# Twelve expert slabs started from a table of their own between the last streams' routing, and the weight folds moved to earlier steps

## The edit

It makes a table for 12 full slabs out of the first six streams (places known in step 12), loads their rows and weights during steps 14 to 19, and ends the step loops early (19 steps on VectorE, 20 on TensorE and ScalarE). What is left of the routing of the last four streams, and the table of the other 144 slabs, is put between the finishing operations of the first 12 slabs. GpSimd scatters all streams as before and stores the first 12 slabs after the last scatter; their results have buffers of their own. The folds run two a step in steps 10 to 13: ScalarE builds a matrix for each expert (gain on the diagonal plus the fold term), TensorE multiplies it with the weights, and ScalarE copies the result over them, where VectorE combined them before. The slab transposes have one PSUM bank instead of two. Total slabs stay 156. The buffers over the residual are moved; that part, and the rest of the tables, is left out here.

```diff
     EACH = 12
     SLABS = (TOKENS + PAIRS * (SLAB - 1)) // SLAB
     SLABS += -SLABS % EACH
+
+    EARLY = 5
+    assert ((EARLY + 1) * 8 * P - PAIRS * (SLAB - 1)) // SLAB >= EACH
     FAR = 1 << 20
...
-        HALF = [P, SLABS - P]
-        psT = [psum[:, j, 0:4 * HALF[j]].rearrange("p (v j) -> p v j", v=4) for j in range(2)]
+        HALF = [P, SLABS - EACH - P]
+        psE = psum[:, 6, TILES * NE:TILES * NE + 3 * EACH].rearrange("p (v j) -> p v j", v=3)
+        psT = [psum[:, 6, 0:4 * HALF[j]].rearrange("p (v j) -> p v j", v=4) for j in range(2)]
...
-        psX = [psum[:, j, 0:SLAB] for j in range(2)]
+        psX = psum[:, 0, 0:SLAB]
         psH = [by_tile(psum[:, 2 + j, :], HC) for j in range(4)]
-        psY = [psum[:, 6 + j, 0:D] for j in range(2)]
+        psY = [psum[:, j, 0:D] for j in (1, 7)]
...
+        DVE_SLOTS, PE_SLOTS, ACT_SLOTS = STREAMS + X3_LAG, STREAMS + ROWS_LAG, STREAMS + ROWS_LAG
         def not_first(i):
             return not isinstance(i, int) or i > 0
 
 
-        FOLD_FROM = STREAMS - 3
+        FOLD_FROM = 10
+
+        TABLE_FROM = EARLY + PLACE_LAG
...
             for j in range(AWAY):
                 s = HELD + j
+                if j == 5:
+
+                    sp.wait_ge(x3_ready, 5)
+                    sp.dma_start(w1_all[:, :, 0:H], E_W1.rearrange("e p h -> p e h")).then_inc(experts_in[0], 16)
+                    sp.dma_start(w1_all[:, :, H:WB], E_b2.partition_broadcast(P)).then_inc(pads_b2_in, 16)
+                    sp.wait_ge(x3_ready, 6)
+                    sp.dma_start(b1_rows, E_b1).then_inc(experts_in[2], 16)
                 sp.wait_ge(adj_away[j], 16)
                 sp.wait_ge(mix_psum, s - HELD + 1)
                 sp.dma_start(adjT[late_slot(s)].rearrange("p t d -> p (t d)"), adjT_dram[j]).then_inc(adj_back[j], 16)
 
-
-            sp.wait_ge(x3_ready, 5)
-            sp.dma_start(w1_all[:, :, 0:H], E_W1.rearrange("e p h -> p e h")).then_inc(experts_in[0], 16)
-            sp.dma_start(w1_all[:, :, H:WB], E_b2.partition_broadcast(P)).then_inc(experts_in[2], 16)
-            sp.wait_ge(x3_ready, 7)
-            sp.dma_start(b1_rows, E_b1).then_inc(experts_in[3], 16)
-            sp.wait_ge(x3_ready, 14)
+            sp.wait_ge(x3_ready, 11)
...
             def load_rows(n):
-                if n >= EACH:
-                    m = n - EACH
-                    sp.wait_ge(y_stored[m % 4], 16 * (m // 4 + 1))
+                m = n - EACH
+                if n >= 2 * EACH:
+                    sp.wait_ge(y_stored[m % 4], 16 * (m // 4 - 1 + m % 4 // 3))
+                elif n >= EACH:
+                    sp.wait_ge(y_ready, m + 1)
                 at = sp.value_load(slab_row[0:1, n:n + 1], min_val=0, max_val=PAIRS * REGION)
                 sp.dma_start(rows_in[n % EACH], sorted_rows[bass.ds(at, SLAB), :]).then_inc(slab_in[n % EACH], 16)
 
-            def load_weights(u):
-                if u >= 8:
-
-                    sp.wait_ge(y_biased, u - 7)
-                weights(sp, u)
+            def load_weights(n):
+                for u in (2 * n, 2 * n + 1):
+                    if u >= 8:
+
+                        sp.wait_ge(y_biased, u - 7)
+                    weights(sp, u)
+
+
+            sp.wait_ge(tables_ready, 1)
+            for h in range(2):
+                sp.wait_ge(scattered[h], 16 * (EARLY + 1) * TILES // 2)
+            sp.wait_ge(mix_psum, 13)
+            for n in range(FIRST_ROWS):
+                load_rows(n)
+            sp.wait_ge(w1_scaled, NE)
+            sp.wait_ge(pads_b2_in, 16 * 3)
+            for n in range(4):
+                load_weights(n)
+            sp.wait_ge(x3_ready, 13)
+            for n in range(FIRST_ROWS, EACH):
+                load_rows(n)
+            for n in range(4, EACH):
+                load_weights(n)
+
 
             AHEAD = 3
-            sp.wait_ge(tables_ready, 1)
-            sp.wait_ge(pads_in, 16 * 2)
+            sp.wait_ge(tables_ready, 2)
+            load_weights(EACH)
             for h in range(2):
                 sp.wait_ge(scattered[h], 16 * STREAMS * TILES // 2)
-            for n in range(4 + AHEAD):
+            for n in range(EACH, EACH + AHEAD + 1):
                 load_rows(n)
-            for n in range(4, SLABS):
-                load_weights(2 * n)
-                load_weights(2 * n + 1)
+            for n in range(EACH + 1, SLABS):
+                load_weights(n)
                 if n + AHEAD < SLABS:
                     load_rows(n + AHEAD)
 
+            sp.wait_ge(first_stored, 16 * (EACH - 5))
             for q in range(4):
...
+            def scale_first(rows, first):
+                n = rows.shape[1]
+                for q in range(first, first + n):
+                    pool.wait_ge(slab_in[q], 16)
+                nc.gpsimd.tensor_tensor(store_at_first[:, first:first + n], rows[:, :, TOKEN].bitcast(I32),
+                                        slab_skip[:, first:first + n], ALU.add).then_inc(store_known, n)
+                nc.gpsimd.tensor_tensor(row_scales[:, first:first + n], rows[:, :, VAR], minus_half[:, 0:n], ALU.pow
+                                        ).then_inc(scale_pow, n)
+
             for m in range(STREAMS):
...
+                if m == 9:
+                    for rows in row_groups:
...
+                at, rows = (store_at_first, y_first[n]) if n < EACH else (store_at, y_out[n % 4])
                 pool.wait_ge(store_known, n + 1)
                 pool.wait_ge(y_ready, n + 1)
                 nc.gpsimd.indirect_dma_start(
-                    out=out_rows, in_=y_out[n % 4], in_offset=None,
-                    out_offset=bass.IndirectOffsetOnAxis(ap=store_at[n % EACH][:, :].bitcast(U32), axis=0),
-                    bounds_check=TOKENS - 1, oob_is_err=False).then_inc(y_stored[n % 4], 16)
+                    out=out_rows, in_=rows, in_offset=None,
+                    out_offset=bass.IndirectOffsetOnAxis(ap=at[:, n % EACH:n % EACH + 1].bitcast(U32), axis=0),
+                    bounds_check=TOKENS - 1, oob_is_err=False
+                ).then_inc(first_stored if 4 <= n < EACH - 1 else y_stored[n % 4], 16)
+
 
             for n in range(6):
-                scale(n)
-            for n in range(SLABS):
+                scale(EACH + n)
+                store(2 * n)
+                store(2 * n + 1)
+            for n in range(EACH, SLABS):
...
-            def fold_weights(e):
-                dve.wait_ge(fold_psum, e + 1)
-                nc.vector.scalar_tensor_tensor(w1_all[:, e, 0:H], w1_all[:, e, 0:H], params[:, e, 0:1], psW,
-                                               ALU.mult, ALU.add).then_inc(w1_scaled, 1)
+            def table(ins):
+                table_at[0] += 1
+                ins.then_inc(table_step, 1)
+                dve.wait_ge(table_step, table_at[0])
+
+            steps = pair_steps[:, 1, :]
+
+
+            def count_slabs(offset):
+                table(nc.vector.tensor_tensor(steps, pair_end[:, :], region_0[:, :], ALU.subtract))
+                table(nc.vector.tensor_scalar(steps, steps, 1.0 / SLAB, offset, ALU.mult, ALU.add))
+                table(nc.vector.tensor_scalar(steps, steps, float(1 << 23), None, ALU.add))
+
+
+            def sum_up():
+                reach, at = 1, 0
+                while reach < PAIRS:
+                    old, new = slab_ends[at], slab_ends[1 - at]
+                    table(nc.vector.tensor_tensor(new[:, LEAD:], old[:, LEAD:], old[:, LEAD - reach:LEAD + PAIRS - reach],
+                                                  ALU.add))
+                    reach, at = 2 * reach, 1 - at
+                assert at == 1
...
+            def first_slabs():
+                count_slabs(0.5 / SLAB - 0.5)
+                nc.vector.tensor_scalar(slab_ends[0][:, LEAD:], steps, -float(1 << 23), None, ALU.add)
+                table(nc.vector.tensor_scalar(steps, steps, -float(1 << 23), None, ALU.add))
+                sum_up()
+                ends, first = slab_ends[1][:, LEAD:], slab_ends[0]
...
+                table_marks["first"] = table_at[0]
+
+            def first_table():
+                dve.wait_ge(table_psum, 1)
+                nc.vector.tensor_scalar(slab_row[:, 0:EACH], psE[:, 0, :], float(P), None, ALU.mult)
+                nc.vector.tensor_scalar(slab_exp[:, 0:EACH, :].rearrange("p j k -> p k j"), psE[:, 1:3, :], float(P),
+                                        None, ALU.mult).then_inc(tables_ready, 1)
...
+            def other_slabs():
+                nc.vector.tensor_scalar(part_of[:, :], slab_j[:, 0:1], 1.0 / P, None, ALU.mult)
+                nc.vector.tensor_tensor(pair_steps[:, 4, 0:PAIRS - 1], pair_end[:, 1:PAIRS], pair_end[:, 0:PAIRS - 1],
+                                        ALU.subtract)
+                count_slabs(0.5 - 0.5 / SLAB)
+                table(nc.vector.tensor_scalar(steps, steps, -float(1 << 23), None, ALU.add))
+                nc.vector.tensor_tensor(slab_ends[0][:, LEAD:], steps, taken[:, 0:PAIRS], ALU.subtract)
+
```

(183 more changed lines are left out.)

186 lines of the change are left out of this document (93 added, 93 removed).

## The computation

```python
x = x + _L0_gnn_ref(_layernorm(x), adj, ...)      # 128 x 128 x 128, f32
x = x + _L0_ffn_ref(_layernorm(x), ...)           # 30 iterations
x = x + _L1_gnn_ref(_layernorm(x), adj, ...)      # A @ f, two products, relu
x = x + _L1_ffn_ref(_layernorm(x), ...)

def _L1_ffn_ref(x, Wr, br, ln_g, ln_b, W1, b1, W2, b2):   # E = 8, H = 512, TOP_K = 2
    xt = x.reshape(N, D)                                  # 16384 tokens, D = 128
    probs = softmax(xt @ Wr + br)
    top_p, top_idx = top_k(probs, TOP_K)
    weights = top_p / top_p.sum(axis=-1, keepdims=True)
    xe = xn[None] * ln_g[:, None, :] + ln_b[:, None, :]   # xn: xt normalized
    h = gelu(einsum('end,edh->enh', xe, W1) + b1)
    y = einsum('enh,ehd->end', h, W2) + b2
    sel = take_along_axis(transpose(y, (1, 0, 2)), top_idx[:, :, None], axis=1)
    return (weights[:, :, None] * sel).sum(axis=1)
```

## The kernel as it stood

| | |
|---|---|
| measured, median of 3 (us) | 2564.8 (2562.69 to 2566.25) |
| the profiled execution, its own time (us) | 2565.01 |
| its span in the trace (us) | 2563.2 |
| PE busy | 2412.4 us, 94% |
| DVE busy | 2086.6 us, 81% |
| ACT busy | 1866.6 us, 73% |
| POOL busy | 2024.1 us, 79% |
| first products of slabs, L1287 | 331.1 us busy, x2496 |
| second products of slabs, L1296 | 330.2 us busy, x2496 |
| scatters of rows, POOL L555 | 123.5 us busy, x128, mean 965 ns |
| stores of slabs, POOL L582 | 161.5 us busy, x156, mean 1035 ns |

### Its profile

How to read it: one execution, slowest core, us unless ns; L and a number is a source line. 1 busy time by engine, 2 the same in 40 slices (tenths; PEclk the granted TensorE clock), 3 DMA queues, 4 the chain that set the end, 5 groups by cost and what they waited for, 6 DMA issues and landing times.

```text
span 2563.2 us, 61446 instructions
## 1 busy us (share of the span) xinstructions
PE 2412.4 (94%) x19950; PEld 2327.0 (91%) x19951; DVE 2086.6 (81%) x5808; ACT 1866.6 (73%) x2280; POOL 2024.1 (79%) x1733
## 2 busy tenths in 40 slices
PE   6929999999999999999999999998883999999998
PEld 6829999999999999999999999988772999999998
DVE  6999999999999999999999999986563444444443
ACT  3879999999999999999999999744430333333333
POOL 5879999999999999999999999983455444444443
PEclk9969999999999999999999999998885999999999
DMA  9200000000000000000000000023122565556554
GB/s 253 77 0 1 0 0 0 0 0 0 0 0 0 0 0 0 0 0 0 0 0 0 0 0 0 4 53 101 35 74 85 211 216 213 211 213 215 212 211 149
DMA packets 124120, 162.43 MB, mean 63 GB/s; under 512 B 14526, under 2 KB 77146, under 8 KB 124032
## 3 DMA queue, kind: packets, MB, share of 16 engines
q1 hardware_dynamic: 113792, 141.64, 16.5%
q0 software_dynamic: 9088, 17.14, 2.0%
q10 hardware_dynamic: 1152, 2.62, 0.3%
HBM read 36.35 MB, written 24.58 MB: 24 GB/s over the span
## 4 chain that ended last, share of the span: by engine, by line
DVE 58%; PE 30%; issue 7%; ACT 2%; POOL 1%; another core or an unknown queue 1%; DMA 1%; SPq 0%; DVEq 0%; POOLq 0%; ACTq 0%
DVE pair_stats L605 25%; DVE state L689 19%; PE psum L1287 11%; PE psum L1296 11%; DVE state L670 7%; PE psum L1119 3%; PE psum L1109 2%; DVE it_vars L609 1%; DVE x_stats L605 1%; ACT state L984 1%; POOL sorted_rows L555 1%; PE psum L1277 1%; PE psum L1246 1%; DVE state L685 1%
## 5 line engine op out<-in xcount | busy, mean ns | idle before, releaser
L1119 PEld LDWEIGHTS psum<-w_ffn,turned 128*128 128x128 f32 x7680 | 1009.5, 192 | 36.1
L1119 PE MATMUL psum<-w_ffn,turned 128*128 128x128 f32 x7680 | 1013.0, 275 | 0.0
L510 POOL TENSOR_TENSOR it_rstd<-it_vars,minus_half 128x8 f32<-128x8 f32 x480 | 785.7, 1637 | 0.0
L513 POOL TENSOR_TENSOR state<-state,it_rstd 128x768 f32<-128x768 f32 x480 | 708.2, 1476 | 37.7
L605 DVE BATCH_NORM_STATS2 pair_stats<-state 128x6 f32<-128x256 f32 x1920 | 685.0, 417 | 0.0
L1109 PE MATMUL psum<-ident,state 128*128 128x128 f32 x4352 | 602.9, 282 | 67.3 <-DVE state L685 44.4
L689 DVE SCALAR_TENSOR_TENSOR state<-state,psum 128x1024 f32<-128x1024 f32 x464 | 560.4, 1208 | 0.3 <-ACT state L976 0.2
L1109 PEld LDWEIGHTS psum<-ident,state 128*128 128x128 f32 x4352 | 481.1, 143 | 87.1 <-issue 69.2
L969 ACT COPY turned<-psum 128x1024 f32<-128x1024 f32 x480 | 485.8, 1012 | 78.5 <-PE psum L1109 40.9
L979 ACT ACTIVATE state<-state 128x1024 f32<-128x1024 f32 x480 | 512.8, 1068 | 29.4 <-DVE state L685 9.1
L976 ACT ACTIVATE state<-psum 128x1024 f32<-128x1024 f32 x464 | 480.9, 1036 | 0.0
(11 more groups left out here) (207 smaller groups left out, 1858.3 us busy)
## 6 DMA issues: line engine op xcount, KB each, us to landing
adjT<-resid SPq DMA_DIRECT2D x304, 320.0 KB
adjT<-sorted_rows SPq DMA_DIRECT2D x156, 66.5 KB, 1.9
resid<-in_x_dram SPq DMA_DIRECT2D x16, 512.0 KB, 7.3
state<-in_adj_dram SPq DMA_DIRECT2D x16, 512.0 KB, 7.3
adjT_dram<-adjT SPq DMA_DIRECT2D x7, 512.0 KB, 4.6
adjT<-adjT_dram SPq DMA_DIRECT2D x7, 512.0 KB, 3.4
adjT<-resid ACTq DMA_DIRECT2D x8, 320.0 KB
out_dram<-resid,store_at POOLq DMA_INDIRECT x156, 2.7
```

Source lines behind the costliest of these rows:

```text
L510: nc.gpsimd.tensor_tensor(it_rstd[s % 8][:, :], it_vars[s % 4][:, :], minus_half[:, 0:TILES], ALU.pow).then_inc(it_pow, 1)
L513: nc.gpsimd.tensor_tensor(values[s][:, 0:POOL_TILES, :], values[s][:, 0:POOL_TILES, :], wide(it_rstd[s % 8][:, 0:POOL_TILES]), ALU.mult).t ...
L1119: last = nc.tensor.matmul(dst[:, t, :], stationary(t), moving(t), start=bias is None and m == 0, stop=m == len(terms) - 1, skip_group_chec ...
```

## Expected

TensorE was taken to bound the kernel once the slabs run (busy 50.00 of 50 us). From 2565, less 49 gained by the early slabs, plus 3 for folds and table switches, came 2519 us, range 2506 to 2533.

## Measured

The edit hardly moved the run time (+0.39%).

The changed kernel takes 2575.5 us (median of 8 runs, 2571.5 to 2576.71), against 2564.89 for the kernel before (8 runs beside it): ratio 1.0039, 95% interval 1.0028 to 1.005. It is slower by 10.6 us, where 2519 us was forecast. The profiled execution took 2576.95 us, its span is 2574.9.

The account below looks back on a forecast made before the run.

Parts of the forecast that it names:

- thirteenth slab: First slab needing every scatter: last five streams' scatters end at about 1965, landing, load and normalization put it at 1971 to 1976.
- the work of the slabs leaves the end of the kernel: Twelve slabs move into the gap before the first slab: at full pace 12 x 3.75 = 45 us leave the end.
- one transpose bank is enough: In the steady rounds, the slabs should keep their pace of 3.75 us each with one transpose bank.
- the pace of the twelve slabs: In the gap, the first twelve slabs take 4.5 to 5.3 us each and end at 1967 to 1977.
- The estimate of VectorE's work: During the first twelve slabs: finishing about 1.6 us a slab, plus 25 us of remaining routing and table; 45 us and waits.
- the start of the first slab: In the gap, the first transpose can come at about 1913, behind the logits of the last stream.
- The doubled folds: Two more folds inside the mixing steps, with switches between Exp and Gelu on ScalarE, cost some 3 us.
- a thirteenth slab at 2023: Kernel before: slab 13 begins at 1978 + 45 = 2023; against 1971 to 1976 that gives 47 to 52 us gained.
- The way to a slower kernel: Folds lengthen steps 10 to 13 and mixed VectorE order holds first slabs at 9 us or more: about 2572 us; slower 0.03.

## Afterwards

### Why the prediction was wrong

The main cause of the outcome: while GpSimd issues indirect scatters in long unbroken runs, the other engines start their work late although their inputs are ready. The kernel before could bear that, for its first slab waits for the last scatter in any case; the change put twelve slabs, and the last two streams' places and the second table behind some of them, into such runs. The thirteenth slab, from which both kernels run at the same pace, is turned at 2028.36 instead of 2017.51: 10.85 us later, about the measured 10.6. The twelve slabs took 81.7 us from the first transpose to the thirteenth; with the scatters left out they took 49.0. With a pause after every four scatters and all work done, the changed kernel takes 2526.95 us instead of 2575.5: its first slab is turned at 1899.01 instead of 1946.67, and slabs one to twelve are turned within 47.3 us instead of 70.9. That is 38 us below the kernel before. That it lies inside the range forecast for the change (2506 to 2533) is chance: the steps were shorter than forecast, and TensorE then waits 21.12 us for the last scatters.

- That the work of the slabs leaves the end of the kernel, at full pace, was right. One slab takes 3.68 us in the steady rounds, before and after, and one transpose bank is enough for it. Without scatters on either side the change gains 14.2 us (2501.24 to 2487.04), and with the pauses on either side 39.5 us (2566.48 to 2526.95).
- The miss lies ahead of the thirteenth slab, which was forecast at 1971 to 1976 and came at 2028.36. One failed step is the pace of the twelve slabs: they were put at 4.5 to 5.3 us each (54 to 64 us), from VectorE's work and a low clock, and took 6.8 (81.7 us). The estimate of VectorE's work was no limit: without scatters slabs one to twelve came 3.5 us apart (38.5 us for eleven, transposes running ahead of the products at the start), with the same mixed order and four switches of ScalarE's tables of 1.28 us. What was missing is a price for running beside the scatters. It could be read before: a step took 9.3 us until the scatters began at 1748 us and 15.5 after, where the steps without scatters take 10.1, and 11.2 with the folds among them; TensorE's, VectorE's and ScalarE's busy time fell with it, and idle time stood there marked "remote" and "issue", with no engine found that it waited for. The forecast took these steps as the work's own length.
- The other failed step is larger, 34 us: the start of the first slab was put at 1913, after the last stream's logits, and came at 1946.67. Some 19 us of it are a misreading: the flip (the turning of a stream's rows for the router) at 1906.74 belongs to the stream before the last. In the kernel before the last stream's logits run from 1928.75 to 1932.3:

```profile
1928.75 3.58 PE L1246 MATMUL psum<-wr_c,turned 128*128 128x8 f32 x16 [3.62 <-ACT turned L1051]
```

- The rest of the late start is that the steps grew: the last mix product came 14.7 us late (1921.95 for 1907.28), of which 2.4 us appear with the folds alone moved in the kernel before; the rest was not isolated. Without scatters it is 22.0 us late (1883.71 for 1861.74), but there the folds explain 20.5 us of it, and the steps without folds take 10.0, early loads and early table included. So what else delays it needs the scatters.
- The doubled folds were put at 3 us with the table switches. Alone in the kernel before they cost 4.5 us (2566.19 to 2570.65). Without scatters they are dearer: eight folds added 31.7 us to four steps in the changed kernel, and five added 11 us in the kernel before up to the last mix product. In those steps of the changed kernel TensorE was busy all the time, at a granted clock of 0.76.
- The thirteenth slab was to wait for the last scatter, with five streams' scatters ending at about 1965. In the kernel before they end at 1972.03 already, as GpSimd has pauses between them. In the changed kernel they end at 2005.3, since the last two streams' places stand behind the fourth and fifth slab, and the second table, behind the ninth, came later still: the rows came 20.81 us after GpSimd was free. With the pauses the last scatter is the limit, and slab thirteen comes at 1976.95.
- The gain was counted against a thirteenth slab at 2023 (first slab plus twelve full slabs). In the kernel before it is at 2017.51, since the transposes run ahead at the start: 5.5 us of the forecast gain were not there.
- The way to a slower kernel that the prediction named, slabs at 9 us or more held by VectorE and longer steps by the folds, gave nearly the measured time (2572), for the most part by the wrong cause.

What stays open is what the scatters take from the others. In the changed kernel matmuls of one product, which wait for nothing between them, came 0.7 to 1.4 us apart late in a run of sixteen; it was over some 3 us after the run, and the operations themselves kept their length. That looks like instructions arriving late. The Trainium skill, on the page "Runtime: NRT & Kernel Launch", section "Instruction fetch mechanics", says that each engine holds a small store of instructions, refilled in blocks through a DMA queue of its own, and calls the cost of a new block mostly hidden. The page of the profile does show two queues marked "instruction" (q8 with 37 packets, q14 with 51), and code in loops, the steady slabs, ran at full pace beside GpSimd's stores, but those are also spaced one to a slab; no run here shows that the refilling was what waited. Nor was the form of the scatter separated from the length of its runs, or the pause from the smaller number of scatters under way at once.

### What to carry to other kernels

Work moved into a gap runs under the conditions of the gap: compare the pace of the same kind of work with and without what fills it (here, steps of 9.3 and 15.5 us) before taking the steady pace for it. Where several engines idle at once, marked "issue" or "remote", look at what GpSimd issues in that time, and try breaking long runs of indirect transfers with a wait. A change can be worthless in one order and worth 38 us in another: the pauses alone gained nothing, because the last scatter held the first slab at 1978 to 1979 either way; the early slabs alone lost 10.6 us; and both together took 2564.72 to 2526.95.

### What the hardware showed that was not expected

In runs of sixteen indirect scatters of 128 rows of 532 bytes, one per 1.27 us, TensorE, VectorE and ScalarE stood for 5.7 to 15.3 us at a time. With runs of eight the steps of the kernel before took 15.5 us on average, where they take 11.2 without scatters. With runs of four and pauses of 1.6 us and more, mostly about 2, they take 11.4 us, though GpSimd issues as many. Direct transfers of the same rows, in one run, were issued in 0.53 us each, against 1.27, and did not disturb the others either (steps of 10.0 us), at a higher DMA share (0.33 for 0.27).
